# Third and fourth x chunk pairs split ahead of residual rows and y splits on ScalarE and VectorE

### Which function is being tuned?

```python
t = jnp.einsum('oc,bchw->bohw', Wt, x)      # 1024 -> 512 channels
p = jnp.einsum('oc,bchw->bohw', Wp, x)
g = jnp.einsum('oc,bchw->bohw', Wg, x)
# _rbf_kernel: per image, for k = 0, 1, 2: att[k] = sum(a_k * p**k * g)
y = sum(att[k] * a_k * t**k)
z = jnp.einsum('oc,bchw->bohw', Wz, y)      # 512 -> 1024 channels
zn = (z - mean(z)) / sqrt(var(z) + EPS)     # per image, over all of it
return zn * gn_w + gn_b + x
```

### What does the change do?

In `body(b)`, for all images but the last, ScalarE splits q = 2 right after `copy_z1`, ahead of residual row 4, and q = 3 between the y splits of stages 1 and 2. VectorE splits q = 2 right after q = 1, ahead of row 4, and q = 3 between the same y splits. Rows 5 to 7 follow in one piece behind them. TensorE's, GpSimd's and SyncE's instructions stay as they are.

```diff
 (ScalarE)
                     split_x(b + 1, 0, 1)
                     copy_z1(b, odd)
+                    split_x(b + 1, 0, 2)
                     if not first:
                         finish(b - 1, 4, 5)
                     y_split(b, 1, odd)
+                    split_x(b + 1, 0, 3)
                     y_split(b, 2, odd)
-                    split_x(b + 1, 0, 2)
                     if not first:
-                        finish(b - 1, 5, 7)
-                    split_x(b + 1, 0, 3)
-                    if not first:
-                        finish(b - 1, 7, MZ)
+                        finish(b - 1, 5, MZ)
                     t_to_u(b + 1, 0, 1 - odd)
 (VectorE)
                     split_x(b + 1, 0, 1)
+                    split_x(b + 1, 0, 2)
                     if not first:
                         scale(b - 1, 4, 5)
                     for k in range(KZ):
                         y_split(b, 1, k, odd)
+                    split_x(b + 1, 0, 3)
                     for k in range(KZ):
                         y_split(b, 2, k, odd)
-                    split_x(b + 1, 0, 2)
                     if not first:
-                        scale(b - 1, 5, 7)
-                    split_x(b + 1, 0, 3)
-                    if not first:
-                        scale(b - 1, 7, MZ)
+                        scale(b - 1, 5, MZ)
                     u_to_w(b + 1, 0, 1 - odd)
```

### What did one profiled run look like?

The page is one execution under the profiler, slowest core; times in us unless marked ns, Lnnn a source line. Parts: engine busy times, 40 slices in busy tenths (PEclk is TensorE's granted clock), DMA queues, the critical chain, the costliest instruction groups (busy, mean ns, idle before and its releaser), DMA issues.

```text
span 2721.8 us, 33927 instructions
## 1 busy us (share of the span) xinstructions
PE 2584.7 (95%) x11202; PEld 2123.0 (78%) x11202; DVE 1979.6 (73%) x2789; ACT 878.1 (32%) x1295; POOL 570.6 (21%) x274
## 2 busy tenths in 40 slices
PE   6999999999999999999999999999999999999995
PEld 5778777777877777778888777877787778777784
DVE  8776677777666777776677767776777667776868
ACT  4222222222222222223432443334333433244333
POOL 4321223333212333320110111011100111011102
PEclk8999999999999999999999999999999999999998
DMA  4111111111111111112333443335333443244334
GB/s 155 47 47 62 63 46 62 46 46 46 62 62 47 61 53 49 48 50 93 140 116 104 168 172 130 122 135 181 139 122 124 178 163 124 102 170 170 126 133 159
DMA packets 111385, 280.56 MB, mean 103 GB/s; under 512 B 7840, under 2 KB 7840, under 8 KB 111264
## 3 DMA queue, kind: packets, MB, share of 16 engines
q1 hardware_dynamic: 93984, 216.04, 23.4%
q10 hardware_dynamic: 17280, 62.92, 5.8%
HBM read 211.82 MB, written 67.11 MB: 102 GB/s over the span
## 4 chain that ended last, share of the span: by engine, by line
PE 68%; DVE 13%; issue 10%; ACT 5%; ACTq 1%; DVEq 0%; POOL 0%; POOLq 0%
PE bank_b L355 12%; PE bank_a L355 12%; PE bank_a L356 11%; PE bank_b L356 11%; PE bank_a L357 11%; PE bank_b L357 11%; ACT fin L671 3%; DVE flat_t L810 3%; DVE split_b L792 3%; DVE fin L1008 2%; DVE flat_t L798 1%; DVE y_lo L924 1%; ACTq L676 1%; DVE x_lo L909 1%; ACT x_hi L611 1%
## 5 line engine op out<-in xcount | busy, mean ns | idle before, releaser
L792 DVE TENSOR_TENSOR split_b<-flat_t,split_b 128x512 fp32r<-128x512 f32 x448 | 442.2, 993 | 351.1 <-ACT split_b L535 350.9
L535 ACT CAST split_b<-flat_t 128x512 fp32r<-128x512 f32 x448 | 279.5, 625 | 902.7 <-PE bank_a L357 429.5
L1188 POOL TENSOR_TENSOR flat_t<-flat_t 128x1024 f32<-128x1024 f32 x128 | 349.0, 2736 | 867.0 <-DVE split_b L792 862.7
L355 PE MATMUL bank_b<-split_b,split_a 128*128 128x512 f32 x768 | 301.3, 392 | 28.9 <-DVE split_b L792 28.8
L355 PE MATMUL bank_a<-split_b,split_a 128*128 128x512 f32 x768 | 302.3, 394 | 21.9 <-DVE split_b L792 21.5
L356 PE MATMUL bank_a<-split_b,split_a 128*128 128x512 f32 x768 | 301.1, 392 | 0.0
L357 PE MATMUL bank_a<-split_b,split_a 128*128 128x512 f32 x768 | 301.0, 392 | 0.0
L356 PE MATMUL bank_b<-split_b,split_a 128*128 128x512 f32 x768 | 300.0, 391 | 0.0
L357 PE MATMUL bank_b<-split_b,split_a 128*128 128x512 f32 x768 | 300.0, 391 | 0.0
L1222 POOL TENSOR_TENSOR y_raw<-y_raw 128x1024 f32<-128x1024 f32 x64 | 185.1, 2892 | 297.8 <-DVE y_raw L917 269.1
L924 DVE TENSOR_TENSOR y_lo<-y_raw,y_hi 128x512 fp32r<-128x512 f32 x218 | 181.6, 857 | 88.0 <-ACT y_hi L651 88.0
(11 more groups left out here) (119 smaller groups left out, 5019.6 us busy)
## 6 DMA issues: line engine op xcount, KB each, us to landing
x_raw<-in_x_dram SPq DMA_DIRECT2D x132, 512.0 KB, 3.7
flat_t<-in_x_dram SPq DMA_DIRECT2D x61, 1024.0 KB, 4.9
fin<-in_x_dram SPq DMA_DIRECT2D x120, 512.0 KB, 5.9
out_dram<-fin ACTq DMA_DIRECT2D x116, 512.0 KB, 4.4
flat_t<-in_x_dram SPq DMA_DIRECT2D x4, 512.0 KB, 9.8
flat_t<-in_wpg_t_dram SPq DMA_DIRECT2D x4, 512.0 KB, 10.6
z_sb<-in_wt_t_dram SPq DMA_DIRECT2D x4, 512.0 KB, 4.9
z_sb<-in_wz_t_dram SPq DMA_DIRECT2D x4, 512.0 KB, 6.3
```

Source lines behind the costliest of these rows:

```text
L355: nc.tensor.matmul(bank, hi_w, hi_x, start=first, stop=False, skip_group_check=resumed)
L535: nc.scalar.copy(b_hi[:, k, :], flat_t[:, 4 * B_FROM[j] + k, :]).then_inc(b_hi_ready, 1)
L792: nc.vector.tensor_tensor(b_lo[:, k, :], flat_t[:, 4 * B_FROM[j] + k, :], b_hi[:, k, :].bitcast(FP32), ALU.subtract).then_inc(b_lo_ready, 1)
L1188: nc.gpsimd.tensor_tensor(d, i0, i1, op).then_inc(b_summed, 1)
```

### How fast was the old version?

| | before |
|---|---|
| median time | 2722.09 us |
| the profiled execution's own time / its span | 2723.58 / 2721.8 us |
| mean granted TensorE clock | 0.977 of full |
| TensorE (PE) busy | 2584.7 us (95%) |
| VectorE (DVE) busy | 1979.6 us (73%) |
| ScalarE (ACT) busy | 878.1 us (32%) |
| GpSimd (POOL) busy | 570.6 us (21%) |

### Faster or slower?

Run time went down by 2.4%.

The changed kernel takes 2654.9 us (median of 4 runs, 2652.6 to 2658.93) beside 2722.64 us for the kernel before: a ratio of 0.9758, with a 95% interval of 0.9743 to 0.9772. It is 67.7 us faster. The profiled execution took 2652.6 us with a span of 2650.8 us, so the two traces lie 71.0 us apart; its mean granted clock is 0.993 of full where it was 0.977. Some 4.6 us of the 71.0 lie in stretches that the change doesn't touch: 3.0 in the first phase, where the clock fell behind two waits of 2 us in the trace before and behind none in the trace after, and 1.6 behind a wait of 2.5 us at the end of the kernel, where it did the same.

What follows compares the result with a forecast made beforehand. TensorE was taken as the bound where the change acts, waiting on a late VectorE split. A gain of 4.1 + 2.3 = 6.4 us an image, less 0.3, gives 6.1 x 14 = 85 us, so 2637 us, range 2622 to 2672.

Steps and rivals of the forecast that it cites:

- The third pair: In the t half, its cast and subtraction end near 1867, ahead of 1869.1 us, so TensorE's wait (4.1 us an image) goes.
- The slow clock stretch: Behind TensorE's wait, 6.4 us at a granted clock of 0.64 cost 2.3 us an image, which goes with the wait.
- The fourth pair: In the t half, wanted at 1874.5, its split ends between 1874 and 1875; up to 0.4 us of wait may stay.
- Rows 5 to 7: Moved behind the fourth pair, they delay the t half's evacuation some 3 us, covered by z stage 1 (5.4 us).
- The rival: Fourth pair, behind row 4, stalls TensorE like the third; rows delay z stage 2 by 2 us: 2750 us; slower 0.03.

### Why was the prediction right, and where it was too large?

The main cause is shown. Before the change TensorE stood about 4 us in each of 14 images, waiting for the low part of the third x chunk pair, which VectorE made only behind a residual row and four y splits; behind the wait it ran at half clock for a while. The change makes that low part in time. TensorE's waits for x splits fall from 57.2 to 19.3 us, which is 37.9 us, and the clock no longer falls: before, 7 to 14 matmuls behind each wait started 0.43 us apart instead of 0.227. Added up from the matmuls' starts, those behind the 14 waits lost 28.2 us more than after the change, 2.0 us an image. Together that is 66 us; the medians lie 67.7 us apart. The two traces lie 71.0 us apart, of which 4.6 us come from falls of the clock in stretches that the change doesn't touch.

- **The third pair was forecast to be ready before TensorE wants it. Right.** In the image read from the trace it ended 9.5 us after the start of the half t product (forecast 8.8) and is wanted 10.9 us after it.
- **The slow clock stretch was forecast to go with the wait, 2.3 us an image. Right, and somewhat too large.** The granted clock is 1.00 behind the shorter waits that are left, in all 14 images; the mean rises from 0.977 to 0.993. The mean gain is 2.0 us; the 2.3 was worked out from one image and from the granted clock, not from the matmuls' starts.
- **The fourth pair was forecast to end 15.8 to 16.8 us after the half's start, with 0.3 us of wait left on average. This is the step that failed.** In the image read it ended 18.0 us after it, where 16.3 is wanted, and TensorE waits 1.3 to 1.8 us in 12 of the 14 images, 18.3 us in all 14 where 0.3 x 14 = 4 were allowed. That is 14 of the 18 us by which the forecast of 2637 us fell short of 2654.9; the slow clock stretch, 2.0 us instead of 2.3, makes another 4. The forecast had no sum of GpSimd beside the fourth subtraction. It took 3.37 us instead of the usual 1.2, because the y split that now stands just ahead of it is what GpSimd's fourth y sum waits for: the sum starts 0.10 us before the subtraction, and the subtraction ends 1.08 us after the sum does, as if it had only begun then. With that sum held back until the fourth pair is split, and nothing else changed, the subtraction took 1.23 us and ended 15.9 us after the half's start in the image read, inside the forecast, the waits for x splits fell to 1.0 us and the kernel took 2636.0 us.
- **Rows 5 to 7, moved behind the fourth pair, were forecast to be covered by the z stage 1. Right.** With the change no wait of TensorE for a late evacuation of the t half appears in the trace. The cover is nearly used up, though: with GpSimd's fourth sum held back, TensorE got to the z stage 2 some 1.6 us sooner, and 2.3 us of such waits appeared.
- **The rival, that the fourth pair would stall TensorE in the third's place, names a real danger.** With the third split moved up alone, TensorE waited up to 8.7 us for the fourth pair and the kernel took 2774.44 us, 53 us more than before. With the fourth moved up alone it took 2721.7 us, no change. The two moves are worth their gain only together: the first clears the wait, the second keeps it from coming back one pair later.

What the forecast did not see is how much of the old wait came from the same sum. It also held up the y splits ahead of the third pair (4.64 us for four, 2.50 with the sum held back). With the third pair's split left behind the row and the y splits, the fourth right behind it, and the sum held back, the kernel took 2671.77 us: about three quarters of the change's gain without moving the third pair at all. The waits for x splits were then 28.2 us instead of 57.1.

That the subtraction waits for the whole sum fits the Trainium skill, "SBUF — State Buffer", section "Who interferes with whom": a VectorE instruction with two SBUF inputs contends with a GpSimd instruction that reads SBUF, the port pair that they share is an exclusive lock, and the order of issue decides who blocks. The trace agrees: the sum starts first, and of the subtraction's 3.37 us from 1847.89 on, 2.29 lie before the sum's end at 1850.18 and 1.08 behind it, near the 1.2 that it takes alone.

### What carries over to other kernels?

When a late producer is moved up on an in-order engine, follow every consumer behind it too: the instructions that it overtakes delay the next one, and moving one split alone cost 53 us here where moving two gained 68. Look at what the instruction just ahead of the critical one releases on other engines; a GpSimd sum set off by it held the critical subtraction up by 2.1 us an image, and one more wait on GpSimd, on work that is wanted much later, gave 19 us back. Price a wait of TensorE with the slow clock stretch behind it, which was about a third of the loss here (2.0 beside some 4 us).

### What did the runs show of the hardware?

How long a wait the clock survives is no sharp bound in these runs. Behind the waits of 3.0 to 4.5 us before the change the granted clock fell in 14 of 14 images, to 0.5 of full (1.2 GHz), and the next 7 to 14 matmuls ran at it; behind waits of up to 1.8 us after it in none of 14. Behind 12 waits of 1.9 to 2.5 us, in the run with GpSimd's sum held back and the third pair left in its place, it fell in 5: of five waits of 2.25 to 2.27 us three brought it down and two did not, nor did the longest, of 2.47 us. The first phase, which no edit touches, has 15 waits of about 2 us in each trace, and over the six traces the clock fell behind 5 of these 90. A wait shortened from 4 to 2 us therefore gave back more than its own length: 28.9 us of waits and 21.1 us of clock in 14 images.
